# A QKV projection of seven block products: sums on VectorE, quarters stored one by one, and another order in the first pair

**Profile.** How to read it: one execution, slowest core, us unless ns; L and a number is a source line. 1 busy time by engine, 2 the same in 40 slices (tenths; PEclk the granted TensorE clock), 3 DMA queues, 4 the chain that set the end, 5 groups by cost and what they waited for, 6 DMA issues and landing times. The chain is left out here.

```text
span 3135.0 us, 41256 instructions
## 1 busy us (share of the span) xinstructions
PE 2898.9 (92%) x14168; PEld 2203.8 (70%) x14168; DVE 2136.4 (68%) x3318; ACT 1426.4 (45%) x3203; POOL 1393.6 (44%) x1133
## 2 busy tenths in 40 slices
PE   5989989599999999999999779999999999799999
PEld 4768878366666666666666468888778888687787
DVE  6676665566666666666666676776766667688887
ACT  4343433456666666666666343333433333233332
POOL 5443432233333443333333434444243333778885
PEclk8999999899999999999999889999999999899999
DMA  3424332111111111111111213333522233733323
GB/s 141 181 108 155 115 148 108 68 48 48 47 47 47 47 47 59 48 47 47 54 47 47 104 61 126 115 114 114 175 88 88 88 115 108 226 104 107 106 81 128
DMA packets 100096, 293.75 MB, mean 94 GB/s; under 512 B 11649, under 2 KB 17793, under 8 KB 95361
## 3 DMA queue, kind: packets, MB, share of 16 engines
q1 hardware_dynamic: 99968, 292.09, 27.7%
HBM read 206.07 MB, written 85.98 MB: 93 GB/s over the span
## 5 line engine op out<-in xcount | busy, mean ns | idle before, releaser
L2070 PE MATMUL ff_room<-xy,ring 128*128 128x512 f32 x1860 | 445.3, 391 | 7.9 <-PEq L1134 7.9
L2070 PEld LDWEIGHTS ff_room<-xy,ring 128*128 128x128 f32 x1860 | 350.8, 189 | 81.2 <-issue 8.2
L2070 PE MATMUL ff_room<-xz,ring 128*128 128x512 f32 x1512 | 366.9, 392 | 12.8 <-ACT ends L1787 7.3
L2137 PE MATMUL ff_room<-w_hi,ring 128*128 128x512 f32 x1232 | 342.5, 395 | 23.2 <-DVE acc L1961 18.4
L2070 PEld LDWEIGHTS ff_room<-xz,ring 128*128 128x128 f32 x1512 | 286.0, 189 | 73.9 <-DVE ring L1471 9.7
L2137 PEld LDWEIGHTS ff_room<-w_hi,ring 128*128 128x128 f32 x1232 | 232.6, 190 | 77.8 <-issue 15.1
L1961 DVE TENSOR_TENSOR acc<-ff_room,acc 128x512 f32<-128x512 f32 x336 | 219.3, 685 | 64.6 <-PE ff_room L2137 63.9
L927 ACT ACTIVATE scores<-scores,neg_max 128x128 f32<-128x128 f32 x512 | 199.0, 390 | 106.8 <-DVE neg_max L708 104.9
L1787 ACT ACTIVATE ends<-ff_room 128x512 f32<-128x512 f32 x126 | 75.3, 598 | 378.2 <-PE ff_room L2070 378.2
L978 POOL TENSOR_TENSOR scores<-scores,row_rec 128x512 f32<-128x512 f32 x128 | 133.1, 1039 | 255.9 <-DVE row_rec L1050 255.9
L1907 DVE TENSOR_TENSOR ends<-ends,ff_room 128x512 f32<-128x512 f32 x168 | 115.2, 686 | 180.5 <-ACT ends L1787 167.3
(11 more groups left out here) (217 smaller groups left out, 6597.0 us busy)
## 6 DMA issues: line engine op xcount, KB each, us to landing
words<-in_w SPq DMA_DIRECT2D x86, 512.0 KB, 5.1
qkv<-qres SPq DMA_DIRECT2D x48, 512.0 KB, 2.7
hid<-ends SPq DMA_DIRECT2D x88, 256.0 KB, 3.3
hraw<-hid SPq DMA_DIRECT2D x20, 1024.0 KB, 5.2
qw<-in_w_attn SPq DMA_DIRECT2D x16, 1024.0 KB, 7.9
qx_raw<-xt SPq DMA_DIRECT2D x16, 1024.0 KB, 5.6
qk_in<-qkv SPq DMA_DIRECT2D x16, 1024.0 KB, 4.9
words<-in_w SPq DMA_DIRECT2D x88, 128.0 KB, 2.9
```

Of the source, the lines that this page charges most:

```text
L2070: last = nc.tensor.matmul(out.rearrange("p (a b) -> p a b", a=SETS), l, r, start=not onto and n == 0, stop=n == len(pairs) - 1, skip_group ...
L2137: last = nc.tensor.matmul(bank2(m, j, pair), l, r, start=onto is None and n == 0, stop=n == len(pairs) - 1, skip_group_check=onto is not None)
```

**Starting point.**

- time, median of three runs: 3135.51 us
- the profiled execution, its own time: 3136.8 us
- span of the profiled execution: 3135.0 us
- TensorE matmul busy: 2898.9 us (92%)
- VectorE busy: 2136.4 us (68%)
- ScalarE busy: 1426.4 us (45%)
- GpSimd busy: 1393.6 us (44%)
- mean granted TensorE clock: 0.974

**Reference program.**

```python
x = x + _L0_attn_ref(_layernorm(x, axis=-1), L0_attn_Wqkv, L0_attn_q_ln_w, L0_attn_q_ln_b, L0_attn_k_ln_w, L0_attn_k_ln_b, L0_attn_Wout)
...
qkv = jnp.einsum('bsd,ed->bse', hidden_states, Wqkv)
qkv = jnp.clip(qkv, -CLIP_QKV, CLIP_QKV)
q, k, v = jnp.split(qkv, [D_MODEL, 2 * D_MODEL], axis=-1)
```

**Change tried.**

- The four sums of the left side (`form_sums`) and the two differences by `part` move from GpSimd to VectorE. GpSimd keeps only `normalise`.
- For the first pass `part(0, 1)` is formed from `b12` and `b11` directly, ahead of `differences(0)`; `b21` is loaded second.
- In the first pair the products run in the order 0, 3, 1, 2, 5, 4, 6, and the lists of ScalarE and VectorE are written out for it; the transposes of the second pair come after products 4 and 6.
- At the last pair of a pass VectorE does `c12` right after `c22`, ahead of the remaining operands of the next pass. `differences` for the next pass makes one difference, one pair earlier; its sum (`sum_for`) is made in the last pair.
- Each pair's result is stored in four quarters of 256 KB, each as soon as it is clipped. `output_low(1)` comes after the last pair.

```diff
-    R_ORDER = (0, 2, 1, 3, 4, 5, 6)
+
+    FIRST = (0, 3, 1, 2, 5, 4, 6)
+    LATER = (0, 2, 1, 3, 4, 5, 6)
     C11, CLIP11, C22, CLIP22, C12, CLIP12, CLIP21 = range(1, 8)
     U1, V, U2, U3 = range(1, 5)
 
     def formed(p, j):
-        return 7 * p + R_ORDER.index(j) + 1
+        return 7 * p + (LATER if p else FIRST).index(j) + 1
+
+    def nth(it, j):
+
+        return 7 * it + (j if it else FIRST.index(j)) + 1
+
+    def differed(p, j):
+
+        return 4 * p + ({4: 1, 2: 2, 1: 3, 6: 4} if p else {1: 1, 4: 2, 2: 3, 6: 4})[j]
...
             weights(0, 0, 0, b11, "b11")
+            weights(0, 1, 0, b21, "b21")
             weights(0, 0, 1, b12, "top")
             weights(0, 1, 1, b22, "top")
-            weights(0, 1, 0, b21, "b21")
...
-                    for i in range(2):
-                        sp.wait_ge(s["combined"], 7 * it + (CLIP12, CLIP21)[i])
-                        sp.dma_start(qkv[2 * q + i, :, (p - 1) * D:p * D].rearrange("p (a n) -> p a n", a=2),
-                                     res[:, 2 * i:2 * i + 2, :]).then_inc(stored[i], 16)
-            for i in range(2):
-                sp.wait_ge(stored[i], ALL * 16)
+                    for i, clipped in ((0, CLIP11), (3, CLIP22), (1, CLIP12), (2, CLIP21)):
+                        sp.wait_ge(s["combined"], 7 * it + clipped)
+                        sp.dma_start(qkv[2 * q + i // 2, :, (p - 1) * D + i % 2 * N:(p - 1) * D + (i % 2 + 1) * N],
+                                     res[:, i, :]).then_inc(stored[min(i, 2)], 16)
+            for i in range(3):
+                sp.wait_ge(stored[i], ALL * (32 if i == 2 else 16))
...
-            def part(p, j, one):
-
-                weights_ready(pool, p, 2)
-                weights_ready(pool, p, 5 if j == 1 else 3)
-                if p:
-                    pool.wait_ge(s["mm_done"], 7 * (PAIRS * p - 1) + j + 1)
-                nc.gpsimd.tensor_tensor(r_raw[j][:, :, :], one[:, :, :], t2[:, :, :], ALU.subtract).then_inc(
-                    s["t14_done"], 1)
-
-            def add(n, i, to, one, other, op):
-                if n:
-                    pool.wait_ge(s["l_lo"], 7 * (n - 1) + (2, 3, 5, 6)[i])
-                nc.gpsimd.tensor_tensor(to, one, other, op).then_inc(s["summed"], 1)
-
-            normalise(0)
-            normalise(1)
-            for it in range(-1, ALL - 1):
-                n = it + 1
-                if (p := first_of(it)) is not None:
-                    part(p, 6, b21)
-                if (p := opens(it)) is not None:
-                    part(p, 1, b22)
-                left_ready(pool, n, 0)
-                add(n, 0, s1, a21, a22, ALU.add)
-                pool.wait_ge(s["summed"], 4 * n + 1)
-                add(n, 1, s2, s1, a11, ALU.subtract)
-                add(n, 2, s3, a11, a21, ALU.subtract)
-                pool.wait_ge(s["summed"], 4 * n + 2)
-                add(n, 3, s4, a12, s2, ALU.subtract)
-                if it + 2 < PAIRS:
-                    normalise(2 * it + 4)
-                    normalise(2 * it + 5)
+            for t in range(NB):
+                normalise(t)
...
-            for it in range(-1, ALL):
-                n, run, go_on = it + 1, it >= 0, it + 1 < ALL
+            right_high(0, 0)
+            raw(0)
+            raw(1)
+            left_high(0, 0)
+            right_high(0, 3)
+            left_high(0, 3)
+            right_high(0, 1)
+            left_high(0, 1)
+            left_high(0, 2)
+            right_high(0, 2)
+            right_high(0, 5)
+            left_high(0, 5)
+            snap(0, U1, chain[0], res[:, 0, :], 0)
+            snap(0, V, bank_b, res[:, 4, :], 1)
+            snap(0, U2, chain[0], res[:, 1, :], 2)
+            right_high(0, 4)
+            left_high(0, 4)
+            left_high(0, 6)
+            right_high(0, 6)
+            snap(0, U3, chain[0], res[:, 3, :], 4)
+            raw(2)
+            raw(3)
+            for j in range(6):
+                left_high(1, j)
+            for it in range(1, ALL):
+                n, go_on = it + 1, it + 1 < ALL
...
             def differences(p):
 
                 dve.wait_ge(w_in["top"], 32 * (p + 1))
+                if not p:
+                    dve.wait_ge(s["t_done"], differed(0, 1))
                 nc.vector.tensor_tensor(b12[:, :, :], b22[:, :, :], b12[:, :, :], ALU.subtract).then_inc(s["t_done"], 1)
+                if not p:
+                    sum_for(0)
+
+            def sum_for(p):
                 dve.wait_ge(w_in["b11"], 16 * (p + 1))
-                dve.wait_ge(s["t_done"], 2 * p + 1)
+                dve.wait_ge(s["t_done"], differed(p, 4))
                 nc.vector.tensor_tensor(t2[:, :, :], b12[:, :, :], b11[:, :, :], ALU.add).then_inc(s["t_done"], 1)
+
+            def part(p, j):
+
+                if p:
+                    dve.wait_ge(s["mm_done"], 7 * (PAIRS * p - 1) + j + 1)
+                if p or j == 6:
+                    dve.wait_ge(s["t_done"], differed(p, 2))
+                    one, other = (b22 if j == 1 else b21), t2
+                else:
+                    one, other = b12, b11
+                if j == 6:
+                    dve.wait_ge(w_in["b21"], 16 * (p + 1))
+                else:
+                    dve.wait_ge(w_in["top"], 32 * (p + 1))
+                    dve.wait_ge(w_in["b11"], 16 * (p + 1))
+                nc.vector.tensor_tensor(r_raw[j][:, :, :], one[:, :, :], other[:, :, :], ALU.subtract).then_inc(
+                    s["t_done"], 1)
+
+            def add(n, i, to, one, other, op):
+                if n:
+                    dve.wait_ge(s["l_lo"], nth(n - 1, (1, 2, 4, 5)[i]))
+                nc.vector.tensor_tensor(to, one, other, op).then_inc(s["summed"], 1)
+
+            def form_sums(n):
+                left_ready(dve, n, 0)
+                add(n, 0, s1, a21, a22, ALU.add)
+                dve.wait_ge(s["summed"], 4 * n + 1)
+                add(n, 1, s2, s1, a11, ALU.subtract)
+                add(n, 2, s3, a11, a21, ALU.subtract)
+                dve.wait_ge(s["summed"], 4 * n + 2)
+                add(n, 3, s4, a12, s2, ALU.subtract)
...
+            def c11(it):
+                dve.wait_ge(s["mm_done"], nth(it, 3))
+                dve.wait_ge(s["snapped"], 4 * it + U1)
+                combine(it, C11, res[:, 0, :], res[:, 0, :], bank_c)
+
+            def c22(it):
+                dve.wait_ge(s["snapped"], 4 * it + U3)
+                combine(it, C22, res[:, 3, :], res[:, 3, :], res[:, 4, :])
+
+            def c12(it):
+                dve.wait_ge(s["mm_done"], nth(it, 5))
+                combine(it, C12, res[:, 1, :], res[:, 1, :], bank_b)
+
+            def c21(it):
+                dve.wait_ge(s["mm_done"], 7 * it + 7)
+                if it:
+                    dve.wait_ge(stored[2], 32 * it)
+                nc.vector.tensor_scalar(res[:, 2, :], chain[it % 2], CLIP, -CLIP, ALU.min, ALU.max).then_inc(
+                    s["combined"], 1)
+
             statistics(0)
             statistics(1)
-            for it in range(-1, ALL):
-                n, run, go_on = it + 1, it >= 0, it + 1 < ALL
+            right_low(0, 0)
+            left_low(0, 0)
+            right_low(0, 3)
+            left_low(0, 3)
+            part(0, 1)
+            form_sums(0)
+            right_low(0, 1)
+            left_low(0, 1)
+            differences(0)
+            left_low(0, 2)
+            right_low(0, 2)
+            right_low(0, 5)
+            left_low(0, 5)
+            right_low(0, 4)
+            left_low(0, 4)
+            left_low(0, 6)
+            part(0, 6)
+            statistics(2)
+            statistics(3)
+            right_low(0, 6)
+            form_sums(1)
+            left_low(1, 0)
+            left_low(1, 1)
+            c11(0)
+            c22(0)
+            c12(0)
+            for j in range(2, 6):
+                left_low(1, j)
+            statistics(4)
+            statistics(5)
+            c21(0)
+            for it in range(1, ALL):
+                n, go_on = it + 1, it + 1 < ALL
                 first, opened = first_of(it), opens(it)
-                if run:
-                    left_low(it, 6)
+                left_low(it, 6)
                 if first is not None:
+                    part(first, 6)
                     right_low(first, 5)
+                    right_low(first, 6)
                 if opened is not None and opened < PASSES:
+                    sum_for(opened)
                     right_low(opened, 0)
-                    if opened == 0:
-                        differences(0)
-                if first is not None:
-                    right_low(first, 6)
+                    part(opened, 1)
                 if go_on:
+                    form_sums(n)
                     left_low(n, 0)
                     if opened is not None:
                         right_low(opened, 2)
                         right_low(opened, 1)
                     left_low(n, 1)
-                if run:
```

(145 more changed lines are left out.)

**Forecast.** TensorE was taken to bound the projection, with losses at the opening, the changes of pass and the end. 3135.5 - 20 - 2 - 3 = 3110.5 us, predicted as 3111 us, range 3098 to 3125.

**After the run.** The kernel now needs 0.86% less time.

The changed kernel takes 3108.47 us, the median of four runs (3107.46 to 3112.05), beside 3135.66 us before (3135.17 to 3137.24): 27.2 us less, a ratio of 0.9914 with a 95% interval of 0.9897 to 0.9932. The profiled execution took 3107.46 us, with a span of 3105.6 us.

The account below looks back on a forecast made before the run.

Parts of the forecast that it names:

- the place of one addition: Changes of pass: TensorE's 8.00 and 9.56 us waits come from the bank-freeing addition standing behind next-pass operands; putting it first ends them.
- The waits of 4.74 and 2.27 us: Changes of pass: held up by a difference that no longer takes GpSimd's time, so these waits of 4.74 and 2.27 us go.
- 32 us in reach: Changes of pass: four waits of together 24.6 us, plus an estimated 7 us for slow matmuls after them, can be gained.
- 12 us of new waits: Changes of pass: VectorE's longer list makes next-pass products 5 and 6 and the pair after wait about 6 us per change.
- net 20: Changes of pass: net gain of 32 - 12 = 20 us.
- Inside a pass it goes without waits, so moving sums buys nothing: Inside a pass of the projection: TensorE runs without waits, so moving sums off GpSimd gains nothing there.
- The way to slower: Projection: 96 sums on VectorE make TensorE wait 1.5 us in each of 24 pairs, giving 3147 us; chance of slower 0.05.
- The opening: Start of projection: first product starts about 4.4 us earlier, but VectorE's first-pair list stays nearly as long; 2 us gain.
- The end: End of projection: last results no longer behind a 4.49 us output split, still to be done, and smaller last store; 3 us.

**Why the prediction was right, and where its steps missed.**

The forecast was 3111 us; 3108.47 was measured, 27.2 us less than before. The size held, the mechanism only in part. It was right that most of the gain lies at the changes of pass and that some of it comes back as new waits. But it gave that gain to the place of one addition, while the largest part came from something that stands in none of its terms: GpSimd and VectorE held each other up. That the sum fits is in part luck: 20 us at the changes of pass were forecast from the wrong cause and 21.1 measured, and the opening lost 2.4 us where a gain of 2 was forecast, while the first pass gave 5.5 us where nothing was.

**The main cause.** The gain lies at the two changes of pass, where the trace gives 21.1 us, and its largest part is that GpSimd no longer works beside VectorE there. With both its differences and its sums put back on GpSimd, the order of the lists left as changed, the kernel took 3120.64 us instead of 3108.47, and the pairs around the changes of pass (the eighth to the eighteenth) took 232.30 us instead of 221.55 (242.66 before): 10.8 of the 21.1 us; the differences alone gave back 5.6, the sums alone 3.9. In the kernel before, this is how it looks (the timeline of GpSimd and VectorE):

```profile
223.94 4.56 POOL L258 TENSOR_TENSOR qr_raw<-qw 128x2048 f32<-128x2048 f32 x1 [0.80 <-PE qkv_acc L493]
224.32 4.46 DVE L416 TENSOR_SCALAR qres<-qres 128x512 f32<-128x512 f32 x1
...
374.31 5.01 POOL L258 TENSOR_TENSOR qr_raw<-qw 128x2048 f32<-128x2048 f32 x1 [11.09 <-PE qkv_acc L493]
374.78 6.70 DVE L394 TENSOR_TENSOR qr_lo<-qw,qr_hi 128x2048 fp32r<-128x2048 f32 x1
```

A clip of 0.43 us and a low part of 2.29 us begin just after GpSimd's difference and end only after it: the clip 0.28 us behind it, the low part when its own time is over too (374.31 + 5.01 + 2.29 is 381.6; it ends at 381.48). The Trainium skill, "SBUF — State Buffer", section "Who interferes with whom", says that a VectorE instruction with two SBUF inputs and a GpSimd instruction that reads SBUF exclude each other, the later one standing still until the first has finished. By that rule, the trace agrees: the low part, with two such inputs, took 6.70 us for what takes 2.29 alone.

**The long waits of 8.00 and 9.56 us.** In the kernel before, TensorE waits this long in the first pair of passes 2 and 3 for an addition on VectorE that frees one of its banks, the places where it adds up products. The prediction put that down to the addition's place in VectorE's list, behind operands of the next pass. That step failed. With the addition put back to its old places in the changed kernel the time was 3107.96 us, the same. Put early in the kernel before, it cut the two waits to 4.23 and 6.12 us, but the pair behind each got 2.1 and 2.6 us longer, and 2.8 us of gain were left at the changes of pass. And with GpSimd's work put back and the addition early, TensorE waited 6.53 and 6.54 us for it again: VectorE worked without a gap up to it, and its operations beside GpSimd's took 8.0 us more than their usual length. So what stood ahead of the addition, and how long it was held, counted for more than its rank.

**The waits of 4.74 and 2.27 us.** These came in the last pair of passes 1 and 2, when a copy on ScalarE was late. The prediction credited the difference that no longer takes GpSimd's time. With the differences back on GpSimd, alone or together with the sums, those pairs stayed at 19.04 us, the length of a pair without a wait: the step was wrong as put. Only when VectorE's first difference and its sum were taken back to their old place as well (with all of GpSimd's work back) did the waits return, with 4.64 and 0.75 us, and 5.3 us more were lost at the changes of pass. GpSimd does have a hand in the first of them, by another way than its own time: the low part that lets the next rows be loaded took 4.82 us beside its difference in the kernel before, instead of 0.69. So making VectorE's first difference a pair earlier is a second, smaller cause; what it is worth without GpSimd's work was not run. The last 5.0 us of the 21.1 (242.66 less 237.64) were not split by a run made on that kernel; the early addition alone gained 2.8 in the kernel before. The stores in quarters were not tried alone.

**32 us in reach, 12 us of new waits, net 20.** The prediction added the four waits to an estimate of 7 us for slow matmuls behind them, and took 12 us off for waits on VectorE's longer list. These sizes held. The five pairs with waits at the changes of pass were 33.2 us above 19.04 us each before (25.98, 30.14, 19.59, 21.60 and 31.11 us); in the changed kernel two of them are 5.4 and 6.7 us above it (24.45 and 25.73 us), 12.1 together. The place was a little off: the prediction had products 5 and 6 and the next pair wait for VectorE's list; it is product 4, by way of ScalarE. From the timeline after:

```profile
223.64 2.28 DVE L432 TENSOR_TENSOR qr_raw<-qw 128x2048 f32<-128x2048 f32 x1
...
225.96 1.91 ACT L286 ACTIVATE qr_hi<-qr_raw 128x2048 fp32r<-128x2048 f32 x1 [6.13 <-DVE qr_raw L432]
227.77 0.58 ACT L304 ACTIVATE qres<-qkv_acc 128x512 f32<-128x512 f32 x1
```

ScalarE idles 6.13 us for VectorE's second difference, makes the high part of it, and only then copies the result of product 2, for which product 4 waits until 228.40 us.

**"Inside a pass it goes without waits, so moving sums buys nothing."** True of passes 2 and 3 (19.04 us a pair in both kernels), wrong of the first, which gave 5.5 us: its pairs took mostly 21.83 us and now take 20.86. TensorE waited 0.47 us in each for the same addition, a wait that the trace before had in it and the prediction passed over; the rest of the 0.97 us lies in the matmuls next to it. Here the order does count: the addition put ahead of the statistics, with GpSimd keeping its sums, brought all 5.5 us. With the sums on VectorE and the addition behind the statistics 1.5 us were lost, so either half of the change brings most of it.

**The way to slower: 96 sums on VectorE at 0.57 us.** They took 0.69 us each, 66.0 us in all, and still made no wait in passes 2 and 3 away from the changes of pass, where a pair stayed at 19.04 us. The low parts and clips that VectorE already had took 78.1 us less, about as much as everything that came over (79.7 us with the differences).

**The opening: 2 us of gain forecast, 2.4 us of loss measured.** The first product did start 4.46 us earlier, as forecast. But the first pair took 47.84 us instead of 44.63 and the second 26.85 instead of 23.17. The trace shows waits for VectorE's list (4.21 and 4.37 us for low parts, 2.45 us for rows whose statistics stand behind the second pair's low parts) and for ScalarE (4.92 us). No run took the opening apart, so this is read from the trace and not shown by an experiment. The early addition alone, with the old first pair, reached the third pair at 85.72 us, the changed kernel at 90.25.

**The end: 3 us forecast, 2.4 measured.** From the start of the projection's last matmul to the attention's first it takes 21.09 us instead of 23.52. The output split that the prediction counted as still to be done now ends at 535.62 us, and the attention's first load is issued at 535.89, so it may still hold that load up; no run shows what the split or the smaller store is worth.

**What to carry to other kernels.**

Moving work off a lightly loaded GpSimd onto a busy VectorE can shorten VectorE's own time: look for VectorE operations that take several times their usual length beside a GpSimd one, and count that time before judging which engine has room. A wait that the profile puts down to one operation may only move elsewhere when that operation is put forward and the engine's whole list up to the next need stays too long; put the operation back alone to find out. And where an operation frees a buffer for the next load, keep everything that can be made a pair earlier out of the list ahead of it.

**What the runs showed of the hardware.**

- GpSimd and VectorE hold each other in both directions. In the kernel before, GpSimd's difference of 128x2048 took 4.56 to 5.01 us; VectorE operations that began behind such a difference took 4.46, 5.00, 5.06 and 6.70 us in the kernels here. Where a VectorE low part had begun first, the difference took 6.45 us (timeline of the changed kernel with all of GpSimd's work back, below). GpSimd's sums of 128x512 took 1.28 us with nothing beside them on VectorE and 3.35 us beside a VectorE low part, which itself took 3.38 instead of 2.29 us. The clip held for 4.46 us has one input in SBUF, so this is not only a matter of operations with two.

```profile
198.74 2.29 DVE L420 TENSOR_TENSOR qr_lo<-qw,qr_hi 128x2048 fp32r<-128x2048 f32 x1 [0.96 <-ACT qr_hi L313]
...
199.07 6.45 POOL L266 TENSOR_TENSOR qr_raw<-qw 128x2048 f32<-128x2048 f32 x1 [9.17 <-PE qkv_acc L595]
```

- The granted TensorE clock follows the waits. From 200 to 230 us and from 230 to 260 us it was 0.88 and 0.83 before, with waits of 4.74 and 8.00 us there, and is 0.97 and 0.98 in the changed kernel, with one of 3.77 us. After the waits of 4.74, 8.00 and 9.56 us four matmuls took 2.07 to 2.08 us, after the 2.27 us wait 1.20, and 1.07 without a wait. From the view by windows of the changed kernel (busy us of each engine and instructions, granted clock, DMA share, GB/s):

```profile
200.00:230.00 30.00, 26.23 (x113) 21.38 (x112) 29.86 (x27) 18.20 (x20) 0.00 (x0) 0.97 0.24 82
230.00:260.00 30.00, 30.00 (x131) 24.78 (x130) 21.26 (x37) 10.79 (x19) 0.00 (x0) 0.98 0.38 141
```
